# First tiles of two stages loaded and measured inside the stage before, and a second PSUM place in the tail

### What does this kernel compute?

```python
# x: (16, 2048, 1024) f32; layer 0: a decaying scan, then a ternary feed-forward with a depthwise convolution
x = x + ln(scan_block(ln(x), ...))       # rmsnorm, u = x W_in, s = decay*s + u, s W_out + x W_skip
h = conv3(bit_linear(ln(x), w1)); x = x + ln(bit_linear(silu(h), w2))   # 1024 -> 4096 -> 1024
# layer 1: attention over the 16 heads of one token, then a low-rank feed-forward
q, k, v = (bitlinear(ln(x), w) for w in (wq, wk, wv))
scores = einsum('bshd,bstd->bsht', q, k) / 8; ctx = einsum('bsht,bstd->bshd', softmax(scores), v)
x = x + ln(bitlinear(ctx.swapaxes(1, 2).reshape(B, S, D), wo))
x = x + ln(gelu(ln(x) @ U1 @ V1 + b1) @ U2 @ V2 + b2)
# bitlinear: activations rounded to 8 bits by each token's largest magnitude (in layer 1 after an
# rmsnorm), weights rounded to -1, 0, 1 by the mean magnitude of the whole matrix
```

### Which lines change?

The buffers, the loads and the measuring of the feed-forward's first window move into a class `FfnFront` whose buffers live in all stages; its four tiles serve the scan stage as its last four x buffers. The scan loop issues the four loads at n = 28 and the 11 steps of the measuring at n = 30 to 35; the mean of the second weight matrix is taken at n = 33. The same is done for the tail (`TailFront`): eight loads of the attention result at the first step of the last window of attention, the sums of the first four tiles at its steps 8, 10, 12 and 14. In the tail, tiles 1 and 3 of the output projection accumulate in `psQ` instead of `psO`.

```diff
-    xs = [sb(stk, nc, "a_xs%d" % i, [128, 1024], F32) for i in range(12)]
+    xs = [sb(stk, nc, "a_xs%d" % i, [128, 1024], F32) for i in range(8)] + lead.xs
...
         fetch(n)
+    lead.constants()
     stats(4)
...
             if n + 9 < NT:
                 fetch(n + 9)
+        if n == 28:
+            for i in range(4):
+                lead.fetch(i, [store[i], store[20 + i]])
+        if n == NT + 1:
+            fw.mean(1, psU[0], ufree[(7, 0)])
         if n == 12:
             ufree[(3, 0)] = fw.mean(0, psU[0], ufree[(3, 0)])
...
         if n < NT:
             finish(n)
+        if n >= 30:
+            for i in range(2 * n - 60, min(11, 2 * n - 58)):
+                lead.normalise(i)
     return [store[n] for n in range(NT)]
...
+class FfnFront:
+
+    def __init__(self, p, stk, com, dram, x_in):
+        nc = p.nc
+        self.p, self.com, self.dram = p, com, dram
+        self.x_t = x_in.rearrange("(n p) d -> n p d", p=128)
+        self.xs = [sb(stk, nc, "c_xs%d" % i, [128, 1024], F32) for i in range(4)]
+        self.bst = [sb(stk, nc, "c_bst%d" % i, [128, 2, 6], F32) for i in range(4)]
+        self.mv = [sb(stk, nc, "c_mv%d" % i, [128, 4, 2], F32) for i in range(2)]
+        self.sm = [sb(stk, nc, "c_sm%d" % i, [128, 8, 4], F32) for i in range(2)]
+        self.cw = sb(stk, nc, "c_cw", [128, 3, 32], F32)
+        self.cb = sb(stk, nc, "c_cb", [128, 32], F32)
+        self.x_ld, self.aggr_t, self.cen_t, self.am_t, self.small_t, self.q_t = (
+            {}, {}, {}, {}, {}, {})
+
+    def constants(self):
+        self.p.copy("sync", "c_const", self.cw[:], self.dram["conv_w"][:])
+        self.t_const = self.p.copy("sync", "c_const", self.cb[:], self.dram["conv_b"][:])
+
+    def fetch(self, n, need):
+        self.x_ld[n] = self.p.copy("sync", "c_x%d" % (n % 4), self.xs[n % 4][:], self.x_t[n],
+                                   after=need)
+
+    def normalise(self, i, k=0):
+        p, com, xs, bst = self.p, self.com, self.xs, self.bst
+        x_ld, aggr_t, cen_t, am_t, small_t, q_t = (
+            self.x_ld, self.aggr_t, self.cen_t, self.am_t, self.small_t, self.q_t)
         b = k % 2
-        m, s_ = mv[b], sm[b]
+        m, s_ = self.mv[b], self.sm[b]
         if i in (0, 2, 4, 6):
             s = i // 2
             n = 4 * k + s
...
+
+    def normalise(k, i):
+        b = k % 2
+        s_ = sm[b]
+        if i <= 10 and k:
+            lead.normalise(i, k)
         if i in (13, 16, 19, 22):
...
-    for n in range(4):
-        fetch(n)
     edge_load()
     fw.dst[1] = [w2[:, n, :] for n in range(32)]
-    fw.mean(1, psR, None)
     ring = [spare.bitcast(F32)[:, 1024 * i:1024 * (i + 1)] for i in range(6)]
     rt = [spare[:, 2 * 1024 * 6 + 1024 * i:2 * 1024 * 6 + 1024 * (i + 1)] for i in range(2)]
     stream = fw.run([("round", 1, n) for n in range(32)], ring, [None] * 6, rt, None, [], 1)
     fetch_residual(0)
-    for i in range(32):
+    for i in range(11, 32):
         normalise(0, i)
...
+class TailFront:
+
+    def __init__(self, p, stk, com, aw, front, ctx_dram):
+        nc = p.nc
+        self.p, self.com, self.mwc = p, com, aw.mwc
+        self.c_t = ctx_dram.rearrange("(n p) d -> n p d", p=128)
+        self.cs = [front.xs[i // 4][:, i % 4, :] for i in range(8)]
+        self.sm = [sb(stk, nc, "o_sm%d" % i, [128, 9, 4], F32) for i in range(3)]
+        self.c_ld, self.meas, self.small = {}, {}, {}
+
+    def fetch(self, n, need):
+        self.c_ld[n] = self.p.copy("sync", "o_c%d" % (n % 8), self.cs[n % 8], self.c_t[n], after=need)
+
+    def sums_of(self, n, dump, need=()):
+        p, com, mwc = self.p, self.com, self.mwc
+        c_ld, meas, small = self.c_ld, self.meas, self.small
+        cs, sm, NCS = self.cs, self.sm, len(self.cs)
+        k, s = n // 4, n % 4
+        c, m = cs[n % NCS], sm[k % 3]
+        t1 = p.op("vector", lambda E: E.reduce_max(
+            m[:, 0, s:s + 1], c, axis=AX.X, apply_absolute_value=True),
+            after=[c_ld[n]] + list(need))
+        t2 = p.op("scalar", lambda E: E.activation(
+            dump, c, AF.Square, accum_out=m[:, 1, s:s + 1]),
+            after=[c_ld[n]] + list(need) +
+            ([meas[n - 1][1]] if n else []))
+        meas[n] = [t1, t2]
+        if s == 3:
...
+        if k == NWIN - 1:
+            if i == 0:
+                for n in range(8):
+                    tail.fetch(n, [z_t[4 * k + 3], ctx_t[14], ctx_t[15]])
+            if i in (8, 10, 12, 14):
+                tail.sums_of((i - 8) // 2, zt[0][:].bitcast(BF16), [free["zt"][0]])
...
-    tl = sb(stk, nc, "o_tl", [128, 1024], F32)
+    tl = spare[:, 20480:24576].bitcast(F32)
...
+        tail.fetch(n, [z_t[n - NCS]])
+
+    def measure(n):
+        k = n // 4
+        tail.sums_of(n, sq[:], [tl_t[4 * (k - 3) + 3]] if k >= 3 else [])
+
...
+    def target(n):
+        return psQ[:].rearrange("p c t -> p (c t)") if n in (1, 3) else psO[:]
+
     def multiply(n, half):
-        t = None
+        t, o = None, target(n)
         for c in range(8):
             t = p.op("tensor", lambda E, c=c: E.matmul(
-                psO[:, 512 * half:512 * (half + 1)], cqT[n % 2][:, c, :],
+                o[:, 512 * half:512 * (half + 1)], cqT[n % 2][:, c, :],
                 wo[:, c, 512 * half:512 * (half + 1)], start=(c == 0), stop=(c == 7)),
-                after=[cqT_t[n], free["O"]], sig=(c == 7))
+                after=[cqT_t[n]] + (free["Q"] if n in (1, 3) else [free["O"]]), sig=(c == 7))
         mm_t[(n, half)] = mm_t[n] = t
 
     def close(n, half):
         k, s = n // 4, n % 4
         v, m, bs = pm[n % 2], sm[k % 3], bst[4 + n % 2]
         t = p.op("vector", lambda E: E.bn_stats(
-            bs[:, half, :], psO[:, 512 * half:512 * (half + 1)]),
+            bs[:, half, :], target(n)[:, 512 * half:512 * (half + 1)]),
             after=[mm_t[(n, half)], tl_t[n - 2] if n >= 2 else None])
         if half == 0:
             return
@@ -1533,9 +1590,14 @@
 
     def leave(n):
         v, t = pm[n % 2], small[("o", n)]
-        free["O"] = tl_t[n] = p.op("scalar", lambda E: E.activation(
-            tl[:], psO[:], AF.Identity, bias=v[:, 4:5], scale=v[:, 3:4]),
+        tl_t[n] = p.op("scalar", lambda E: E.activation(
+            tl[:], target(n), AF.Identity, bias=v[:, 4:5], scale=v[:, 3:4]),
             after=[t, x3_t[n - 1] if n else None])
+
+        if n in (1, 3):
+            free["Q"] = [tl_t[n]]
+        else:
+            free["O"] = tl_t[n]
...
-        at(32 * (k - 1) - 43 + 5 * s, measure, n)
+        if k:
+            at(32 * (k - 1) - 43 + 5 * s, measure, n)
```

More of the change, by code:

```diff
@@ L203, in __init__, with build_l0_attn @@
         self.ready = self.tok_ident
-def build_l0_attn(p, stk, com, dram, x_in, x_out, w1, fw, shared):
+def build_l0_attn(p, stk, com, dram, x_in, x_out, w1, fw, shared, lead):
     nc = p.nc
@@ L580, in mean @@
         return read
-def build_l0_ffn(p, stk, com, dram, w1, fw, aw, shared, front, x_in, x_out):
+class FfnFront:
[23 more added lines that the diff above has]
+        m, s_ = self.mv[b], self.sm[b]
+        if i in (0, 2, 4, 6):
+            s = i // 2
+            n = 4 * k + s
+            x = xs[n % 4]
+            bs = bst[n % 2]
+            p.op("vector", lambda E: E.bn_stats(bs[:, 0, :], x[:, 0:512]),
+                 after=[x_ld[n], aggr_t.get(n - 2)], sig=False)
+            t = p.op("vector", lambda E: E.bn_stats(bs[:, 1, :], x[:, 512:1024]))
+            t = p.op("vector", lambda E: E.bn_aggr(m[:, s, :], bs[:]),
+                     after=[t, small_t.get(k - 2)])
+            aggr_t[n] = t
+            cen_t[n] = p.op("gpsimd", lambda E: E.tensor_scalar(
+                x[:], x[:], m[:, s, 0:1], None, ALU.subtract), after=[t])
+        if i in (3, 5, 7, 9):
+            s = (i - 3) // 2
+            n = 4 * k + s
+            x = xs[n % 4]
+            am_t[n] = p.op("vector", lambda E: E.reduce_max(
+                s_[:, 0, s:s + 1], x[:], axis=AX.X, apply_absolute_value=True),
+                after=[cen_t[n], small_t.get(k - 2)])
+        if i == 10:
+            am, ve, rs, a, a7, rc, iv, _ = (s_[:, j, :] for j in range(8))
+            g = "gpsimd"
+            t = p.op(g, lambda E: E.tensor_scalar(ve, m[:, :, 1], 1e-5, None, ALU.add),
+                     after=[am_t[4 * k + s] for s in range(4)] +
+                     [q_t.get(4 * (k - 2) + 3)])
+            t = p.op(g, lambda E: E.tensor_tensor(rs, ve, com.expo[:, 0, :], ALU.pow), after=[t])
+            t = p.op(g, lambda E: E.tensor_tensor(a, am, rs, ALU.mult), after=[t])
+            t = p.op(g, lambda E: E.tensor_scalar(
+                a7, a, 1e-5, 1.0 / 127.0, ALU.max, ALU.mult), after=[t])
+            t = p.op(g, lambda E: E.tensor_tensor(rc, a7, com.expo[:, 1, :], ALU.pow), after=[t])
+            small_t[k] = p.op(g, lambda E: E.tensor_tensor(iv, rc, rs, ALU.mult), after=[t])
@@ L584, in build_l0_ffn @@
+def build_l0_ffn(p, stk, com, w1, fw, aw, shared, front, lead, x_in, x_out):
     nc = p.nc
     w2 = sb(stk, nc, "c_w2", [128, 32, 1024], FP8)
```

(67 more changed lines are left out.)

### Where does the old version spend its time?

The page is one execution under the profiler, slowest core; times in us unless marked ns, Lnnn a source line. Parts: engine busy times, 40 slices in busy tenths (PEclk is TensorE's granted clock), DMA queues, the critical chain, the costliest instruction groups (busy, mean ns, idle before and its releaser), DMA issues.

```text
span 2769.7 us, 34388 instructions; the slowest of 8 cores (2749.7 to 2769.7 us)
## 1 busy us (share of the span) xinstructions
PE 2140.3 (77%) x11460; PEld 1009.6 (36%) x11460; DVE 1907.6 (69%) x3275; ACT 1616.8 (58%) x2462; POOL 1208.9 (44%) x1431
## 2 busy tenths in 40 slices
PE   1776744669898989889887747888889469888885
PEld 0332312324343434344333313444445224333332
DVE  2557656998888887888766753787877554666553
ACT  1565544656464655455476533777778547666654
POOL 4444544135546464646343662222220144555544
PEclk9888876889999999999999968999999589999997
DMA  6576654411010111110143723544444672222111
GB/s 218 183 254 241 236 177 160 152 38 61 31 62 31 61 39 54 38 67 25 51 162 137 265 92 62 106 113 96 103 73 81 155 168 69 100 99 91 69 39 76
DMA packets 155705, 300.30 MB, mean 108 GB/s; under 512 B 77534, under 2 KB 83678, under 8 KB 155532
## 3 DMA queue, kind: packets, MB, share of 16 engines
q1 hardware_dynamic: 142136, 269.78, 31.7%
q10 hardware_dynamic: 7412, 23.09, 2.2%
q0 software_dynamic: 5984, 5.24, 1.3%
HBM read 227.29 MB, written 75.50 MB: 109 GB/s over the span
## 4 chain that ended last, share of the span: by engine, by line
PE 36%; DVE 32%; POOL 12%; ACT 10%; issue 6%; DMA 4%; ACTq 1%; SPq 0%; POOLq 0%; DVEq 0%
PE c_psH L790 8%; PE c_psO L902 5%; PE b_psP L1251 5%; DVE c_cv L805 3%; DVE c_cv L802 3%; POOL c_h2a L1083 3%; PE f_psO L1507 2%; PE a_psY L356 2%; DVE c_w L552 2%; PE b_psP L1272 2%; PE f_psH L1595 2%; ACT c_cv L796 1%; PE f_psQ L1608 1%; DVE c_mxb L834 1%; DVE c_mnb L834 1%
## 5 line engine op out<-in xcount | busy, mean ns | idle before, releaser
L790 PE MATMUL c_psH<-c_xqT,c_w 128*128 128x512 bf16 x2048 | 524.4, 403 | 108.7 <-DVE c_cv L805 107.7
L790 PEld LDWEIGHTS c_psH<-c_xqT,c_w 128*128 128x128 fp8e4 x2048 | 202.5, 102 | 378.1 <-issue 181.7
L802 DVE SCALAR_TENSOR_TENSOR c_cv<-c_psH,c_cw,c_cv 128x510 f32<-128x510 f32 x256 | 189.3, 740 | 162.8 <-ACT c_cv L796 161.7
L796 ACT ACTIVATE c_cv<-c_psH,c_cw 128x512 f32<-128x512 f32 x256 | 174.6, 682 | 211.3 <-PE c_psH L790 210.6
L902 PE MATMUL c_psO<-c_w,c_h2b 128*128 128x512 fp8e4 x1024 | 255.2, 398 | 33.7 <-DVE c_h2b L892 33.7
L902 PE MATMUL c_psO<-c_w,c_h2a 128*128 128x512 fp8e4 x1024 | 248.9, 388 | 0.0
L1312 ACT ACTIVATE b_pr<-b_psS,b_nb,b_scl 128x128 bf16<-128x128 f32 x512 | 192.1, 464 | 92.9 <-DVE b_nb L1308 92.3
L1251 PE MATMUL b_psP<-b_xqT,c_w 128*128 128x512 bf16 x1024 | 236.0, 384 | 4.7 <-DVE b_qg L1262 3.1
L1600 ACT ACTIVATE f_hs<-f_psH,f_b 128x512 bf16<-128x512 f32 x256 | 168.1, 684 | 116.7 <-PE f_psH L1595 116.6
L1083 POOL TENSOR_SCALAR c_h2a<-c_h2a,b_mv 128x1024 f32<-128x1024 f32 x32 | 92.3, 2884 | 313.5 <-DVE b_mv L1081 313.5
L885 ACT ACTIVATE c_ur<-c_uf,cmagic 128x512 f16<-128x512 f32 x256 | 179.8, 711 | 43.2 <-POOL c_uf L877 34.4
(11 more groups left out here) (287 smaller groups left out, 4566.4 us busy)
## 6 DMA issues: line engine op xcount, KB each, us to landing
a_xs<-x SPq DMA_DIRECT2D x32, 512.0 KB, 5.4
x<-a_xs ACTq DMA_DIRECT2D x32, 512.0 KB, 4.6
c_xs<-x SPq DMA_DIRECT2D x32, 512.0 KB, 3.6
c_xr<-x SPq DMA_DIRECT2D x32, 512.0 KB, 3.3
c_h2b<-c_w2t SPq DMA_DIRECT2D x32, 512.0 KB, 3.7
x<-c_xr SPq DMA_DIRECT2D x32, 512.0 KB, 2.6
c_h2a<-x SPq DMA_DIRECT2D x8, 2048.0 KB, 10.2
b_ctx<-b_cx SPq DMA_DIRECT2D x32, 512.0 KB, 4.0
```

What stands on the lines that cost most here:

```text
L790: t = p.op("tensor", lambda E, c=c: E.matmul(h[:], w1[:, c, 128 * i:128 * (i + 1)], xqT[b][:, c, :], start=(c == 0), stop=(c == 7)), after ...
L796: conv_t[(k, i)] = p.op("scalar", lambda E: E.activation(a[:], h[:], AF.Identity, scale=cw[:, 1, i:i + 1]), after=[t, t_const, silu_t.get( ...
L802: t = p.op("vector", lambda E: E.scalar_tensor_tensor(a[:, 1:511], h[:, 0:510], cw[:, 0, i:i + 1], a[:, 1:511], ALU.mult, ALU.add), after= ...
```

### What were the times without the change?

| what | before |
| --- | --- |
| median of 3 runs | 2773.49 us (2771.88 to 2775.11) |
| profiled execution | 2771.26 us; span of its slowest core (5) 2769.7 us |
| spans of the cores | 2749.7 to 2769.7 us, mean granted clock 0.909 to 0.913 |
| TensorE / VectorE / ScalarE / GpSimd busy | 77% / 69% / 58% / 44% |

### What did the forecast say?

No single engine was taken to bound the kernel at the two stage boundaries, but the length of the chain of first-tile loads, statistics and scale operations; 2773.5 - 14 - 20 + 3 = 2742.5 us, predicted 2743, range 2732 to 2754.

### Faster or slower?

The edit saved 0.8% of the run time.

Predicted were 2743 us (2732 to 2754). Executions in which one die was granted a lower clock are left out of the comparisons, two of the first four among them; the other two took 2755.08 and 2748.62 us against 2774.3 us before; a second measurement of the same two kernels gave 2752.42 us (median of 4, 2750.57 to 2754.07) against 2775.63 us (median of 7). The ratios are 0.992 (95% interval 0.9896 to 0.9944) and 0.9924 (0.9906 to 0.9942): 0.8% faster, some 22 us, where 31 us had been forecast.

What follows compares the result with a forecast made beforehand.

Steps and rivals of the forecast that it cites:

- First boundary: Scan stage to feed-forward: first matmul at 431.3 instead of 445.57 us, 14 us gained, all reaching the end.
- GpSimd's row: At the first boundary: three centrings of 2.84 us behind residual additions, the last ending at 415.9 us, scales 4.8 us later.
- Second boundary: Attention to tail: with tiles loaded and measured inside attention, the first scaling starts about 15 us earlier.
- Second PSUM place: In the tail: the fourth tile's matmuls no longer wait 4.62 us for ScalarE to empty the place, 5 us gained.
- Fewer bytes in the tail's crowd: In the tail: bytes of the moved loads leave the crowd around the weight loads; no size given.
- Attention: Four reductions and four squares added in attention: 3 us given back of about 5 us of added ScalarE work.
- The granted clock: First feed-forward window and tail start: clock lower for longer as TensorE pauses less, 2785 us; chance of slower 0.02.

Runs made afterwards that it cites:

- both halves and one PSUM place: The changed kernel with all tiles of the tail's output projection in the one PSUM place of before; ratio 0.9922 to the kernel before, 2740.5 us per core.
- the second half alone: Kernel before plus only the tail's tiles loaded and measured inside attention, one PSUM place; ratio 0.9948, 2750.3 us per core.
- the second run: The changed kernel run once more, unaltered; ratio 0.9924 to the kernel before, 2741.5 us per core.
- the first half alone: Kernel before plus only the feed-forward's tiles loaded and measured in the scan stage, one PSUM place; ratio 1.0001, seven of eight executions 2751 to 2758 us per core.

### Why was the prediction right in its direction and range, and two fifths too large in its gain?

**The main cause.** The time falls by 21 us per core because two waits at stage boundaries end earlier, and nothing that lies between takes them back. From the scan stage's last rescaling to the first scaling of the feed-forward 31.3 us became 21.1; from the last context product of attention to the first scaling of the tail 22.2 us became 7.9. Together 24.4 us; attention gives back 3.2. ("Per core" is the mean of the eight cores' spans: 2762.1 us before, 2741.4 us after.) With the second boundary's loads and sums alone the kernel was 11.8 us faster per core (ratio 0.9948), the first boundary's on top of them brought 8.9 us more, and with both halves and one PSUM place the ratio was 0.9922, as much as with two (0.9924).

**First boundary: 14 us forecast, 10.1 measured.** The forecast added up GpSimd's row alone: one centring of four hides under the scan stage, and behind the last rescaling two residual additions and three centrings follow each other without a gap, so that the last centring ends 13.1 us after it, at 415.9 on core 5. That the additions would have to wait for centrings was right: the last one starts at 415.70. The step that failed took GpSimd to be always supplied and undisturbed; it has no term for VectorE, which delivers the statistics. On core 5 the same row took 16.2 us. Two of VectorE's roundings, 0.69 us each when nothing is in the way, took 1.52 us across the end of a centring and 2.70 us during a residual addition, the third tile's statistics came late behind them, and GpSimd idled for 2.10 us before the third centring; and a centring and an addition beside such roundings took 3.27 and 2.76 us instead of 2.85 and 2.34. The rest of the shortfall lies elsewhere: the 14 us were read on core 5, where the stretch had been 32.1 us and not 31.3. With all eleven steps of the measuring moved behind the last residual addition the stretch took 20.8 us instead of 21.1 and the kernel the same time: what the first half brings is the wait of 10.6 us (11.4 on core 5) in which GpSimd stood still for store, barrier and loads, and only that. Whoever wants more has to shorten both rows: with the first window's centring on VectorE the boundary took 20.3 us, for VectorE was then busy until 16.6 us after the last rescaling.

**Second boundary: 15 us forecast, 14.3 measured.** Loads issued after the barrier, sums, and eight small operations of GpSimd stood between barrier and first scaling; all of it now lies in attention. This term was right. What is left, 7.9 us, is the last tile's store (3.9 us from issue to landing is the median of these stores) and the barrier; no run takes the two apart.

**Second PSUM place: 5 us forecast, 0 measured.** The wait of 4.62 us before the fourth tile's matmuls was real and is gone, and it was not the last wait of its stretch. The fourth tile's matmuls do end 4.5 us earlier, but its statistics stand on VectorE behind the third tile's, and those wait for a chain of GpSimd group scales, a ScalarE eviction and a residual addition that the change does not touch. The forecast took a removed wait for removed time without asking what else the same tile waits for next. Counted from the tail's first scaling (mean of 8 cores), the fourth tile's matmuls began at 35.0 us with two places and at 38.6 with one, its eviction at 46.4 and 46.9, and the fifth tile's matmuls at 49.5 and 48.4: nothing of the head start reaches the next tile. With one place the stretch from first scaling to first hidden activation took 71.8 us, with two 72.4.

**Fewer bytes in the tail's crowd: no term in the sum, and none measured.** The next four tiles' loads no longer stop VectorE (1.39 us before their reduction in the kernel before). The first tile's matmuls took 5.6 and 5.8 us in the two runs of the changed kernel and 5.9 before (mean of 8 cores; core 5 alone, with 6.46 after 4.96, would mislead). The 72 us did not move.

**Attention: 3 us forecast, 3.2 measured** (504.1 to 507.3 us), and 507.5 us with the second half alone. The size was right; that it is ScalarE's squares, by which the forecast priced it, is not shown. TensorE's waits for VectorE, which got the reductions, grew by 1.7 to 2.1 us over the last 80 us of attention, those for ScalarE by 0.4 to 0.8, and no run had the squares without the reductions and loads.

**The granted clock**, the way in which the kernel could have ended slower, did not fall: 0.910 before and 0.911 after on the slowest core.

**The scan stage: nothing forecast, 3.0 us measured.** Its last rescaling came 3 us later in both runs of the changed kernel. About 1 us of it lies in the last two steps, 8.2 and 12.0 us instead of 9.6 and 9.6 (8.4 and 12.0 in the second run). The rest does not follow the change: with the first half alone, whose scan stage is the changed one, the last rescaling came at 399.7 us (399.4 before), and with the scan stage untouched and only the second half made it came at 401.6. How the loads fell in these executions may account for it; that is not shown.

The sum as measured, 10.1 + 14.3 - 3.2 - 1.0 = 20.2 us, stands beside 20.7 us per core. Against the forecast's 31 us the misses all point one way: 4 us too much at the first boundary, 5 us for the second PSUM place, 1 us not counted in the scan stage. None hides another; the range held them because its upper end lay 11 us above the forecast.

### What carries over to other kernels?

Ask of work that is to be moved across a barrier whether the engine that does it has room on the other side. Where it has not, as GpSimd here with its centrings behind the last residual additions, the move brings only the wait between its last operation of one stage and its first of the next (10.6 us); read that gap from the timeline and take it as the gain. Where it has, as GpSimd at the end of attention (0.00 us busy in its last 100 us before the change), the work itself is gained too: 14.3 us, some 4 of them GpSimd's small operations. A wait that a second buffer removes counts only if the next operation on the same data is not held up by another engine's order. Work put into a stage where an engine is 80% busy costs; here about 5 us of squares on ScalarE and as much of reductions on VectorE cost 3.2.

### What did the runs show of the hardware that had not been expected?

VectorE's `tensor_scalar` between SBUF buffers is held up while GpSimd runs a residual addition, but not in the same way while GpSimd runs a centring. Core 5 of the changed kernel:

```profile
392.80 3.46 POOL L632 TENSOR_SCALAR c_xs<-c_xs,c_mv 128x1024 f32<-128x1024 f32 x1 [0.18 <-DVE c_mv L629]
393.29 1.49 DVE L561 TENSOR_SCALAR c_w<-a_rt 128x1024 fp8e4<-128x1024 bf16 x1
...
394.70 0.68 DVE L558 TENSOR_SCALAR a_rt<-a_stout 128x1024 bf16<-128x1024 f32 x1
...
395.41 1.40 DVE L561 TENSOR_SCALAR c_w<-a_rt 128x1024 fp8e4<-128x1024 bf16 x1
396.24 2.77 POOL L406 TENSOR_TENSOR a_xs<-a_tt,a_xs 128x1024 f32<-128x1024 f32 x1
396.73 2.82 DVE L558 TENSOR_SCALAR a_rt<-a_stout 128x1024 bf16<-128x1024 f32 x1
```

The rounding that started at 396.73, during an addition, took 2.82 us and ended 0.54 us after the addition (396.24 + 2.77 = 399.01), where it takes 0.69 us alone; all eight cores show 2.82 or 2.83. The one that started at 394.70, during a centring, took its 0.68 us and ended before the centring did, on all eight cores; the two beside it took 1.49 and 1.40 us, and the centring 3.46 us instead of 2.85. Statistics of 128x512 beside either kept their 0.64 to 0.69 us. The Trainium skill says on its page "SBUF — State Buffer", section "SBUF: two separate sides", that VectorE in its two-port modes and GpSimd share one port pair under an exclusive lock, and that whoever comes second is blocked for the whole instruction. The traces agree beside the additions, also for a centring in f32 on VectorE (0.75 us alone, 2.75 beside an addition). Beside GpSimd's centrings they do not: there roundings of 0.68 to 1.49 us began and ended while the centring lasted, and the centring took up to 0.6 us longer. Why the two kinds of GpSimd operation differ, no run shows.

It works the other way as well. GpSimd's power of one column (L394) took 1.20 us before, while VectorE was rounding weights (roundings at 390.38, 391.05, 391.66 and 392.38), and 0.56 us in the changed kernel, where statistics of the next stage happened to stand there. With the small operations in front of it and behind it that is 1.04 us of work instead of 2.47. So the last but one scan step became 1.4 us shorter, 8.2 us instead of 9.6, and the last one longer, 12.0 us. No run changed the roundings alone, so the cause is read from the traces and not tested.
